# Resident attention weights, loads three groups ahead, and later waits for constants in a decoder layer

## The diff under test

`w` and `wo` hold all eight groups. The loads of group g+3 (projection) and g+2 (output) are issued at the first block of group g; groups 0 to 2 and output groups 0 and 1 are loaded at the start. The feed-forward weights take over the memory of `w` and are loaded two 128-row chunks at a time in groups 5 to 7, each once the projection of the group that lay there is done. `x1`, `x2`, `cph` and `cpl` lie in the memory of `s_rows`. VectorE's wait for the constants (rotary table, identity, mask) moves from ahead of the loop to its first rotation. ScalarE converts identity and mask after the fourth block instead of the second, and it issues the store of the split scales there, which the sync queue issued before. The sync queue issues `s_rows` of a group at its K block instead of its V block: ahead of the `k_sw` of that group instead of behind it.

```diff
+S_ROWS_AT = K
-QKV_RING, OUT_RING = 3, 3
+WF_LOAD = 2
+LOADED_AHEAD = 3
-        w = sb("w", [P, QKV_RING, QKV_W], F16)
-        wo = sb("wo", [P, OUT_RING, OUT_W], F16)
+        w = sb("w", [P, NKV, QKV_W], F16)
+        wo = sb("wo", [P, NKV, OUT_W], F16)
-        wf = sb("wf", [P, IC, FFN_W], F16)
+        wf = w[:].rearrange("p g c -> p (g c)")[:, 0:IC * FFN_W].rearrange("p (i c) -> p i c", i=IC)
...
@@ sync
-            sp.wait_ge(s_split, 2)
-            sp.dma_start(s_parts[0].rearrange("m g (p c) -> (g p) m c", c=P), s16[:]).then_inc(s_sent, 16)
-            sp.wait_ge(s_sent, 16)
             for what, g, i in steps:
-                if what == "project" and i == V:
+                if what == "project" and i == S_ROWS_AT:
+                    if g == 0:
+                        sp.wait_ge(s_sent, 16)
                     if g >= 2:
                         sp.wait_ge(wo_scaled, 2 * (g - 2) + 2)
                     sp.dma_start(s_rows[:, g % 2], s_parts[:, :, g, :].to_broadcast([P, 2, OUT_W])
...
@@ gpsimd
             def load_qkv(g):
-                if g >= QKV_RING:
-                    pool.wait_ge(sums, 2 * BLOCKS * (g - QKV_RING + 1))
...
             def load_out(g):
-                if g >= OUT_RING:
-                    pool.wait_ge(out_done, REP * (g - OUT_RING + 1))
...
             def load_ffn(n):
-                part_of = slice(n * IC_LOAD, min(IC, (n + 1) * IC_LOAD))
+                part_of = slice(n * WF_LOAD, min(IC, (n + 1) * WF_LOAD))
+                pool.wait_ge(sums, 2 * BLOCKS * (n + 1))
...
-            for g in range(PIECEWISE):
+            load_qkv(0)
+            for g in range(1, LOADED_AHEAD):
                 load_qkv(g)
-            load_qkv(PIECEWISE)
-            load_out(0)
+                load_out(g - 1)
...
-                    if i == QUERY[0] and g > 0:
-                        load_out(g)
-                    if i == QUERY[0] and 0 <= g - 4 < len(f_in):
-                        load_ffn(g - 4)
+                    if i == QUERY[0] and g + LOADED_AHEAD < NKV + 1:
+                        if g + LOADED_AHEAD < NKV:
+                            load_qkv(g + LOADED_AHEAD)
+                        load_out(g + LOADED_AHEAD - 1)
+                    if i in (QUERY[0], QUERY[2]) and 0 <= 2 * (g - 5) + i // 2 < len(f_in):
+                        load_ffn(2 * (g - 5) + i // 2)
...
-                    if i == 1 and 1 <= g < NKV - 2:
-                        load_qkv(g + 2)
...
@@ scalar
                     if n == 1:
+                        act.wait_ge(s32_in, 16)
+                        nc.scalar.activation(s_top[:], s32[:], ACT.Copy, scale=S_UNIT).then_inc(s_top_ready, 1)
+                    if n == 3:
+                        act.wait_ge(s_split, 2)
+                        act.dma_start(s_parts[0].rearrange("m g (p c) -> (g p) m c", c=P), s16[:]).then_inc(s_sent, 16)
                         act.wait_ge(const_in, 48)
...
-                        act.wait_ge(s32_in, 16)
-                        nc.scalar.activation(s_top[:], s32[:], ACT.Copy, scale=S_UNIT).then_inc(s_top_ready, 1)
...
@@ vector
             dve.wait_ge(scale_in, 16)
-            dve.wait_ge(const_in, 48)
...
                 elif what == "rotate_q":
                     dve.wait_ge(whole, BLOCKS * g + QUERY[2 * i + 1] + 1)
+                    if g == 0:
+                        dve.wait_ge(const_in, 48)
```

More of the change, by code:

```diff
@@ L61 @@
 IC = -(-INTER // P)
-IC_LOAD = 3
 IC_FIRST = 3
@@ L178, in decoder_layer @@
         ct = sb("ct", [P, KC, SEQS, SEQ], F32)
-        x1 = sb("x1", [P, TILES, HID], F32)
+        late = s_rows[:].rearrange("p a m c -> p (a m c)")
+        late32 = late.bitcast(F32)
+        x1 = late32[:, 0:TILES * HID].rearrange("p (t f) -> p t f", t=TILES)
         idle = sb("idle", [P, HID], F16)[:]
@@ L193, in decoder_layer @@
         ctl = sb("ctl", [P, KC, SEQS, SEQ], F16)
-        cph = sb("cph", [P, 3, HID], F16)
-        cpl = sb("cpl", [P, 3, HID], F16)
+        cph = late[:, 4 * TILES * HID:4 * TILES * HID + 3 * HID].rearrange("p (a f) -> p a f", a=3)
+        cpl = late[:, 4 * TILES * HID + 3 * HID:4 * TILES * HID + 6 * HID].rearrange("p (a f) -> p a f", a=3)
         un = pt[:].rearrange("p a t c -> p a (t c)").rearrange("p a (n c) -> p a n c", n=KC)
@@ L198, in decoder_layer @@
         x1h, x1l = (a[:].rearrange("p k c -> p (k c)").rearrange("p (t f) -> p t f", t=TILES) for a in (xh, xl))
-        x2 = sb("x2", [P, TILES, HID], F32)
+        x2 = late32[:, TILES * HID:2 * TILES * HID].rearrange("p (t f) -> p t f", t=TILES)
         x2h, x2l = xh, xl
@@ L221, in decoder_layer @@
         wo_centered, wo_scaled, out_done = sem("wo_centered"), sem("wo_scaled"), sem("out_done")
-        f_in = [sem(f"f_in{i}") for i in range(0, IC, IC_LOAD)]
+        f_in = [sem(f"f_in{i}") for i in range(0, IC, WF_LOAD)]
         x_in = [sem("x_in0"), sem("x_in1")]
@@ L359, in load_qkv @@
                     cols = slice(i * width, (i + 1) * width)
-                    pool.dma_start(w[:, g % QKV_RING, cols], w_qkv[g, :, cols]).then_inc(arrived, 16)
+                    pool.dma_start(w[:, g, cols], w_qkv[g, :, cols]).then_inc(arrived, 16)
             def load_out(g):
-                if g >= OUT_RING:
-                    pool.wait_ge(out_done, REP * (g - OUT_RING + 1))
-                pool.dma_start(wo[:, g % OUT_RING, :], w_out[g]).then_inc(wo_in[g], 16)
+                pool.dma_start(wo[:, g, :], w_out[g]).then_inc(wo_in[g], 16)
             def load_ffn(n):
-                part_of = slice(n * IC_LOAD, min(IC, (n + 1) * IC_LOAD))
+                part_of = slice(n * WF_LOAD, min(IC, (n + 1) * WF_LOAD))
+                pool.wait_ge(sums, 2 * BLOCKS * (n + 1))
                 pool.dma_start(wf[:, part_of, :], w_ffn[:, part_of, :]).then_inc(f_in[n], 16)
-            for g in range(PIECEWISE):
+            load_qkv(0)
+            for g in range(1, LOADED_AHEAD):
                 load_qkv(g)
-            load_qkv(PIECEWISE)
-            load_out(0)
+                load_out(g - 1)
             nc.gpsimd.memset(minus_one[:], -1.0)
@@ L569, in center @@
                 cols = slice(i * PIECE * BLOCK_W, (i + 1) * PIECE * BLOCK_W)
-                nc.vector.tensor_scalar(w[:, g % QKV_RING, cols], w[:, g % QKV_RING, cols], -8.0, None,
+                nc.vector.tensor_scalar(w[:, g, cols], w[:, g, cols], -8.0, None,
                                         ALU.add).then_inc(centered, 1)
@@ L600, in _ @@
                 elif what == "scale_out":
-                    codes, parity = wo[:, g % OUT_RING, :], g % 2
+                    codes, parity = wo[:, g, :], g % 2
                     if i == 0:
@@ L807, in _ @@
                         out = ring[unit_n % RING][:, c % 2 * TOK:(c % 2 + 1) * TOK]
-                        lhs = w[:, g % QKV_RING, i * BLOCK_W + c * HD:i * BLOCK_W + (c + 1) * HD]
+                        lhs = w[:, g, i * BLOCK_W + c * HD:i * BLOCK_W + (c + 1) * HD]
                         nc.tensor.matmul(out, lhs, xh[:, c, :], start=True, stop=False)
@@ L826, in _ @@
                         cols = slice(h * HID, (h + 1) * HID)
-                        high, low = wo[:, g % OUT_RING, cols], wo_low[:, par, cols]
+                        high, low = wo[:, g, cols], wo_low[:, par, cols]
                         begin, end = g == 0 and h == 0, g == NKV - 1 and h == REP - 1
@@ L960, in _ @@
                     ic, tiles = ffn[n]
-                    pe.wait_ge(f_in[ic // IC_LOAD], 16)
+                    pe.wait_ge(f_in[ic // WF_LOAD], 16)
                     if n in (0, IC_FIRST):
```

## The program it belongs to

```python
w = (codes - 8.0) * repeat(scales, 128, axis=0)          # q, k, v, o weights are 4-bit codes
q, k, v = rope(x @ wq), rope(x @ wk), x @ wv             # k, v shared by 4 query heads
attn = softmax(q @ k.T * 128**-0.5 + causal) @ v @ wo
x = layernorm(x + attn)
x = layernorm(x + softmax(ctx.T @ x / 8) @ ctx.T)        # per sequence, 512 x 512
x = layernorm(x + (silu(x @ Wg * ag) * (x @ Wu * au)) @ Wd * ad)
```

## Where the time went without the edit

| what | value |
| --- | --- |
| time, median of 3 runs | 291.16 us (290.91 to 291.74) |
| span of the profiled execution | 288.8 us on the slowest core (272.8 to 288.8 us over the cores) |
| busy share of TensorE, VectorE, GpSimd, ScalarE | 76%, 63%, 44%, 41% |
| stretch 47 to 200 us (attention): VectorE busy, GpSimd busy | 102.39 us, 81.79 us of 153 us |
| same stretch: TensorE busy, granted clock | 113.15 us, 0.83 |
| same stretch: DMA engines' busy share, rate | 0.76, 157 GB/s |
| stretch 200 to 289 us (cross-attention, feed-forward): DMA share | 0.03 |

### Its profile

The page is one execution under the profiler, slowest core; times in us unless marked ns, Lnnn a source line. Parts: engine busy times, 40 slices in busy tenths (PEclk is TensorE's granted clock), DMA queues, the critical chain, the costliest instruction groups (busy, mean ns, idle before and its releaser), DMA issues.

```text
span 288.8 us, 4579 instructions; the slowest of 8 cores (272.8 to 288.8 us)
## 1 busy us (share of the span) xinstructions
PE 220.1 (76%) x1512; PEld 141.7 (49%) x1512; DVE 182.8 (63%) x333; ACT 119.0 (41%) x370; POOL 127.8 (44%) x142
## 2 busy tenths in 40 slices
PE   6458764998937871975699095997889999799990
PEld 2244643755614641553367054564443566667760
DVE  1257589579809943873787195785647977753355
ACT  3233281254522370336046122552514897743340
POOL 6053967366608733582746074592543433100001
PEclk9769797589786997799699779599999999999997
DMA  6995587963994469858947996935000000000001
GB/s 122 178 164 114 126 201 114 149 129 74 171 178 101 124 151 207 196 166 172 230 104 157 208 185 204 164 92 165 2 0 0 2 0 2 3 2 0 2 1 73
DMA packets 11927, 32.02 MB, mean 111 GB/s; under 512 B 2176, under 2 KB 3712, under 8 KB 11520
## 3 DMA queue, kind: packets, MB, share of 16 engines
q0 software_dynamic: 3456, 14.81, 29.9%
q1 hardware_dynamic: 8448, 16.92, 23.1%
HBM read 40.71 MB, written 0.59 MB: 143 GB/s over the span
## 4 chain that ended last, share of the span: by engine, by line
PE 30%; issue 21%; POOL 18%; DMA 14%; DVE 10%; ACT 3%; SPq 2%; POOLq 1%; DVEq 0%; ACTq 0%
POOL q_all L396 7%; DMA q_sw<-q_js 5%; DMA mask<-in_mask_d 4%; POOL q_js L297 4%; PE ring L899 3%; DMA s_parts<-s 3%; POOL pn L419 2%; DVE part L590 2%; PE acc L829 2%; PE ps_o L872 2%; PE acc L830 2%; PE ps_s L844 2%; DMA k_sw<-k_js 2%; PE acc L831 2%; PE acc L950 2%
## 5 line engine op out<-in xcount | busy, mean ns | idle before, releaser
L809 PE MATMUL ring<-xh,w 128*128 128x256 f16 x192 | 52.9, 306 | 12.3 <-issue 7.1
L458 ACT ACTIVATE part<-ring,sc_qkv 128x256 f32<-128x256 f32 x96 | 40.5, 479 | 46.3 <-PE ring L810 38.5
L810 PE MATMUL ring<-xl,w 128*128 128x256 f16 x192 | 52.6, 305 | 0.0
L590 DVE SCALAR_TENSOR_TENSOR part<-ring,sc_qkv,part 128x256 f32<-128x256 f32 x96 | 41.0, 472 | 9.5 <-ACT part L458 4.4
L396 POOL TENSOR_TENSOR q_all<-part 128x256 f32<-128x256 f32 x32 | 28.2, 881 | 30.2 <-DVE part L590 30.1
L570 DVE TENSOR_SCALAR w<-w 128x1024 f16<-128x1024 f16 x24 | 13.8, 574 | 34.3 <-DMA w<-in_w_qkv 34.3
L809 PEld LDWEIGHTS ring<-xh,w 128*128 128x128 f16 x192 | 21.0, 110 | 27.5 <-issue 13.3
L412 POOL TENSOR_TENSOR q_rot<-q_rot,q_sw 128x512 f32<-128x512 f32 x16 | 20.3, 1275 | 22.2 <-DMA q_sw<-q_js 19.6
L829 PE MATMUL acc<-wo,oh 128*128 128x512 f16 x64 | 27.6, 431 | 2.9 <-DVE ol L653 2.8
L861 PE MATMUL ps_p<-ident,pn 128*128 128x128 f32 x32 | 7.0, 357 | 29.2 <-POOL pn L419 29.2
L419 POOL TENSOR_TENSOR pn<-prob,inv 128x512 f32<-128x512 f32 x8 | 10.2, 1271 | 42.7 <-DVE inv L650 42.7
(11 more groups left out here) (129 smaller groups left out, 500.3 us busy)
## 6 DMA issues: line engine op xcount, KB each, us to landing
s_rows<-s_parts SPq DMA_DIRECT2D x8, 1024.0 KB, 10.8
w<-in_w_qkv POOLq DMA_DIRECT2D x6, 768.0 KB, 15.9
wo<-in_w_out POOLq DMA_DIRECT2D x8, 512.0 KB, 15.0
q_sw<-q_js SPq DMA_DIRECT2D x32, 128.0 KB, 6.0
wf<-in_w_ffn POOLq DMA_DIRECT2D x3, 1152.0 KB, 22.2
w<-in_w_qkv POOLq DMA_DIRECT2D x6, 256.0 KB, 10.8
k_sw<-k_js SPq DMA_DIRECT2D x16, 64.0 KB, 2.1
wf<-in_w_ffn POOLq DMA_DIRECT2D x1, 768.0 KB, 9.9
```

What stands on the lines that cost most here:

```text
L458: nc.scalar.activation(part[:, n % 3, c, :], ring[2 * n % RING][:, c * TOK:(c + 1) * TOK], ACT.Copy, scale=sc_qkv[:, g, i, c:c + 1]).then_ ...
L590: nc.vector.scalar_tensor_tensor(part[:, n % 3, c, :], ring[(2 * n + 1) % RING][:, c * TOK:(c + 1) * TOK], sc_qkv[:, g, i, 2 + c:3 + c], p ...
L809: nc.tensor.matmul(out, lhs, xh[:, c, :], start=True, stop=False)
L810: m = nc.tensor.matmul(out, lhs, xl[:, c, :], start=False, stop=True)
```

## On the chip

The kernel now needs 9.9% more time.

The changed kernel takes 321.94 us (median of 4 runs, 317.76 to 323.13) against 291.45 us before: a ratio of 1.0995, 95% interval 1.094 to 1.105. It is slower by about 30 us.

The account below looks back on a forecast made before the run. The prediction took VectorE, waiting for weight loads, to bound the attention stage. From 291.2 us it took 28.3 us of weight waits and added 12 us of K swap waits, giving 275 us, range 264 to 287.

Parts of the forecast that it names:

- What bounds the kernel: Attention stage: VectorE sets the pace, 102.4 us of work in 153 us, stretched by waiting for a load.
- VectorE's 28.3 us of waits for weights: Attention stage, centering of the next group's projection weights: nearly all of the 28.3 us of waits would go.
- The K swap behind the broadcast: Sync queue: scale rows ahead of the K swap add 2 us of VectorE wait a step, about 12 us over six.
- GpSimd's waits for the query swaps: Attention stage: these waits, 13.5 us, should get a little better.
- Gain and loss: Whole kernel: 28.3 us of weight waits taken off 291.2 us and 12 us of K swap waits added, giving 275 us.
- The start counted as zero: Kernel start: some 3 us gained from mask and query swap, taken back by the delayed first K swap; net zero.
- The way to end slower: Sync queue becomes the limit: K swaps 6 us or more later in seven steps, 42 us added, about 300 us.

## Looking back

### Why the prediction was wrong

**What bounds the kernel: borne out in part.** The forecast read VectorE as the engine that sets the pace in the attention stage, and its waits as what stretches it. The order of one broadcast and one swap that VectorE waits for changed the time by 44.2 us in the changed kernel and by 19.5 us in the old one, which fits it. But a wait was not worth its full length, as the next step shows.

**VectorE's 28.3 us of waits for weights would go, and the time with them: the waits went, the time followed by half.** Over the whole span these waits fell from 34.3 to 5.7 us. With the scale rows (a 1 MB broadcast of output scales) left behind the K swap (the 64 KB exchange of partition halves that VectorE's K rotation needs), the resident weights brought 8.7 us alone and 14.2 us with the changed start. The cores of the kernel before point the same way: the one with the shortest waits for weights, 13.8 us, had a span of 273.9 us, and the slowest one, with 34.3 us, had 288.8 us, 20.5 us more waiting in 14.9 us more time.

**The K swap behind the broadcast would cost 2 us a step, about 12 us: this is the step that failed.** The mechanism was named, its size was off by nearly four: 12 us were forecast, 44.2 us measured. With only the broadcast put back behind the K swap in the changed kernel, the time was 277.75 us against 321.94, so its place costs 44.2 us (in the first group the wait for the stored split scales moves along with it). This is the main cause of the measured outcome: 14.2 us of gain and 44.2 us of loss give the 30 us. It is shown from the other side too: with only the broadcast issued ahead of the K swap in the otherwise old kernel, the time was 311.35 us against 291.9.

VectorE's waits for the K swap rose from 8.3 to 52.9 us: 15.9 us in the first group and 2.7 to 6.6 us in each of the other seven. Of this rise of 44.6 us, 28.5 us went when the broadcast alone was put back; the other 16.1 us came with the earlier weights and the changed start. The estimate could have been nearer. The broadcast was known to take 10.8 us to land, and in the kernel before VectorE came to the K rotation 1.6 to 4.9 us after the K swap was issued. In the changed kernel the broadcast goes out 1.6 to 2.4 us ahead of the K swap in every group but the first. An estimate from these, 10.8 us less some 2 us of lead and some 3 us of work, gives about 6 us a step. GpSimd's waits for the query swaps got a little better, as forecast: 18.3 us over the span against 19.6.

**A wait's price was taken as its own length only.** When the K swap is late, TensorE cannot start the scores: its idle time before those matmuls shows 59.5 us in the changed kernel, 16.2 of it in the first group. The scores then run slower. The first line is TensorE's group of scores in the kernel before, the second in the changed kernel (busy us, mean ns of one | idle before):

```profile
L844 PE MATMUL ps_s<-k_rot,q_rot 128*128 128x64 f32 x128 | 18.1, 304 | 0.0
```

```profile
L847 PE MATMUL ps_s<-k_rot,q_rot 128*128 128x64 f32 x128 | 28.1, 414 | 59.5 <-issue 37.7 <-DVE part L591 16.2 <-DVE k_rot L639 5.6
```

(In the kernel before, the idle time stands at the mask matmul just ahead of this group: 26.0 us.) The granted clock of the attention stretch fell with it, from 0.83 to 0.74 of full speed. In the kernel before, a scores matmul takes 217 ns at the shortest and 422 ns at the longest, about the ratio of the two levels, 2.4 and 1.2 GHz; the median went from 275 to 421 ns in the changed kernel. VectorE pays again: its waits for the scores and for the attention output grew by 18.2 us, and 11.6 us of that went when the broadcast was put back. How much of it the clock alone makes is not shown.

**Gain and loss were subtracted as if they were independent: wrong.** The forecast took 28.3 us off and added the new wait. But with only the broadcast moved and the old loads, the waits for weights fell to 6.6 us by themselves, against 5.7 in the changed kernel. Once each step is held by its K swap, weights that came late are no longer late, and fetching them earlier saves next to nothing more. The changed kernel was even 10.6 us slower than that run.

**The start counted as zero: wrong.** The forecast set the earlier constants against a delayed first K swap. The first K rotation was finished at 44.1 us instead of 31.2, 13 us later. The store of the split scales took 13.2 us instead of 7.4, and the first K swap waited for it and for the broadcast. The store's new place is not the reason: with only the loads changed, and the store in its old place, it took 13.0 us. More than half of the delay comes with the earlier loads. By 16 us the changed kernel has issued 1.75 MB of weight loads that the kernel before issues from 33 us on, and its DMA engines are 98% busy in the first 47 us, against 75%. With the broadcast and the wait for the store put back behind the first K swap, that swap still took 13.6 us and the rotation started at 38.4 us; with the loads alone it started at 39.4 us. These lines of the view of `k_sw` show the first and last start of the K rotation (us, behind the durations in ns), in the kernel before, the changed kernel, the changed kernel with the broadcast put back, and with the loads alone:

```profile
L636 DVE TENSOR_TENSOR k_rot<-k_rot,k_sw x8: 425/780/2075, 31.2 to 198.2; 128x256 f32<-128x256 f32 x8
```

```profile
L639 DVE TENSOR_TENSOR k_rot<-k_rot,k_sw x8: 424/426/426, 44.1 to 225.6; 128x256 f32<-128x256 f32 x8
```

```profile
L639 DVE TENSOR_TENSOR k_rot<-k_rot,k_sw x8: 407/702/1204, 38.4 to 184.8; 128x256 f32<-128x256 f32 x8
```

```profile
L635 DVE TENSOR_TENSOR k_rot<-k_rot,k_sw x8: 408/583/1183, 39.4 to 187.1; 128x256 f32<-128x256 f32 x8
```

**The way to end slower was the right one in its cost, not in its reason.** The forecast saw each K swap landing 6 us or more later in seven steps, 42 us against the 28.3 us removed, gave being slower a chance of 0.09, and priced it at 300 us; its own numbers add up to 305. The swaps did land some 5.5 us later at the median. But its reason, that the steps become so short that the sync queue is the limit, was not what it took: the later steps stayed at 25 to 27 us, and the old loads with the moved broadcast were slow too. It came out at 322 and not 305 because, beside the 44.6 us of K swap waits against 28.6 us of weight waits, 18.2 us of later waits came on top.

**What the resident weights are worth.** Without the moved broadcast they brought 283.19 us alone and 277.75 us with the later constants and the moved store, 9 to 14 us below the kernel before and not 28. From the first K rotation to the last the seven steps took 146.4 us in the 277.75 us run against 167.0 us before, 20.6 us less, and the later start took 7.2 us of that back. VectorE's waits for the K swap were still 24.4 us there against 8.3 (22.6 with the loads alone), and GpSimd's waits for the query swaps 33.0 (in both runs) against 19.6: part of the time won came back as waits for small transfers, in an attention stretch where the DMA engines were busy 79% of the time in the 277.75 us run, instead of 76%.

### What to carry to other kernels

A small transfer that an engine needs soon should not be issued just behind a large one that is needed later: here a 64 KB swap behind a 1 MB broadcast landed in 7.6 us instead of 2.1 at the median, and the kernel lost 44 us by it. When a new wait is put on the engine that sets the pace, price it as the time to landing of what stands ahead minus the work until its use, and then ask which of the old waits it would hide anyway: such savings do not add up with it. Loads asked for earlier also crowd the start: here they shortened seven steps by 20.6 us and the first one began 7.2 us later. A change of several parts should be timed part by part, since here one constant turned a gain of 14 us into a loss of 30.

### What the runs showed that was not expected

- Moving the broadcast to ScalarE's queue helped the K swap only from 7.6 to 5.8 us and raised GpSimd's waits for the query swaps from 18.3 to 52.5 us (33.0 with the broadcast behind the K swap on the sync queue). A transfer issued somewhat earlier on another queue still delays the small ones.
- With the K swap late, TensorE's granted clock in the attention stretch fell from 0.83 to 0.74, and to 0.77 where the moved broadcast was the only change. With the broadcast put back it was 0.85.
- With only the broadcast moved ahead, the weight loads landed in 10.4 us instead of 15.9 at the median, without any change to them.
